# The context side of a second cross-attention, moved into the dispatch and the combination of the expert layer

**Profile.** The page is one execution under the profiler, slowest core; times in us unless marked ns, Lnnn a source line. Parts: engine busy times, 40 slices in busy tenths (PEclk is TensorE's granted clock), DMA queues, the critical chain, the costliest instruction groups (busy, mean ns, idle before and its releaser), DMA issues. The chain is left out here.

```text
span 3278.0 us, 46920 instructions
## 1 busy us (share of the span) xinstructions
PE 2415.4 (74%) x15636; PEld 1784.1 (54%) x15636; DVE 1921.3 (59%) x4641; ACT 1235.8 (38%) x3099; POOL 832.0 (25%) x809
## 2 busy tenths in 40 slices
PE   5877599999959970899999602333328999999962
PEld 3555366666647760799999602323225666666642
DVE  5666678888858863000000158999875555555559
ACT  1222277777734440222222104555423443344321
POOL 1000166666634436000000152222101111111112
PEclk9999799999979985899999855565659999999985
DMA  2000100000031014112221320000010000000001
GB/s 67 1 0 0 36 31 29 30 30 28 24 121 72 32 40 141 33 60 65 68 77 59 79 80 0 0 0 1 0 41 20 20 15 18 19 19 14 18 7 45
DMA packets 113039, 118.02 MB, mean 36 GB/s; under 512 B 26668, under 2 KB 104307, under 8 KB 112036
## 3 DMA queue, kind: packets, MB, share of 16 engines
q1 hardware_dynamic: 107172, 103.84, 10.5%
q0 software_dynamic: 5760, 12.87, 1.3%
HBM read 78.07 MB, written 36.76 MB: 35 GB/s over the span
## 5 line engine op out<-in xcount | busy, mean ns | idle before, releaser
L1513 DVE COPY ex_y<-ex_ps_y 112x512 f32<-112x512 f32 x40 | 27.7, 692 | 563.9 <-PE ex_ps_y L1480 563.9
L1480 PE MATMUL ex_ps_y<-moe_w,ex_hT 128*112 128x256 f32 x1280 | 282.9, 379 | 0.0
L844 ACT ACTIVATE ca_es<-ca_scores,ca_nm 125x112 f32<-125x112 f32 x1024 | 258.2, 403 | 35.3 <-DVE ca_nm L703 35.2
L1470 PE MATMUL ex_ps_h<-ex_xT,moe_w 128*128 128x224 f32 x1280 | 251.1, 355 | 1.1 <-ACT ex_xT L1494 1.1
L1480 PEld LDWEIGHTS ex_ps_y<-moe_w,ex_hT 128*112 128x112 f32 x1280 | 223.3, 177 | 46.8
L1470 PEld LDWEIGHTS ex_ps_h<-ex_xT,moe_w 128*128 128x128 f32 x1280 | 244.0, 192 | 4.4 <-ACT ex_xT L1494 1.5
L1502 ACT ACTIVATE ex_hT<-ex_ps_h 128x448 f32<-128x448 f32 x160 | 87.1, 544 | 407.9 <-PE ex_ps_h L1470 407.9
L703 DVE TENSOR_REDUCE ca_nm<-ca_scores 125x8 f32<-125x896 f32 x192 | 199.1, 1077 | 59.1 <-PE ca_scores L792 59.0
L1910 PE MATMUL gr_ps_q<-ident_bf,gr_qb 112*128 112x112 bf16 x64 | 8.9, 293 | 293.1 <-DVE gr_qb L1809 293.1
L905 POOL TENSOR_TENSOR ca_folded<-ca_es 125x896 f32<-125x896 f32 x96 | 200.2, 2085 | 38.0 <-ACT ca_es L844 31.7
L1542 POOL DMA_INDIRECT co_rows<-expert_out,moe_batch_slots x64 | 63.5, 993 | 573.2 <-PEq L1522 554.0
(11 more groups left out here) (433 smaller groups left out, 5825.8 us busy)
## 6 DMA issues: line engine op xcount, KB each, us to landing
moe_w<-L_ffn_moe_w SPq DMA_DIRECT2D x16, 1024.0 KB
ca_ct<-ctx SPq DMA_DIRECT2D x32, 375.0 KB
lc_ct<-ctx SPq DMA_DIRECT2D x32, 375.0 KB
expert_in<-ma_zeros SPq DMA_DIRECT2D x7, 1280.0 KB
ex_xr<-expert_in SPq DMA_DIRECT2D x40, 224.0 KB, 2.7
expert_out<-ex_y SPq DMA_DIRECT2D x40, 224.0 KB, 2.4
rows_a_x<-x SPq DMA_DIRECT2D x8, 448.0 KB, 10.8
x<-rows_a_x SPq DMA_DIRECT2D x32, 112.0 KB
```

The lines of the kernel that those rows point to most:

```text
L844: last = nc.scalar.activation(es[:, t, a * S:(a + 1) * S], ps_s[0:TN, 2 * i + h // 4, h % 4 * S:(h % 4 + 1) * S], ACT.Exp, bias=nm[:, t, a ...
L1470: last = nc.tensor.matmul(ps_h[h][:, j * R2:(j + 1) * R2], w1s[:, p // PER, i, f * P:(f + 1) * P], xT[:, p % 2, i], start=i == 0, stop=i = ...
L1480: last = nc.tensor.matmul(ps_y[p % 2][0:S, b * D:(b + 1) * D], hT[:, p % 2, f, b * S:(b + 1) * S], w2s[:, p // PER, f], start=f == 0, stop ...
```

**Old kernel.**

| | us |
|---|---|
| median of 3 runs (lowest, highest) | 3274.42 (3273.78, 3275.42) |
| time of the profiled execution | 3279.92 |
| its span | 3278.0 |
| TensorE, VectorE, ScalarE, GpSimd busy | 2415.4, 1921.3, 1235.8, 832.0 |
| routing and dispatch, in the trace from 1221 to 1322 | 101 |
| experts, 1322 to 1873 | 551 |
| combination, 1873 to 1960 | 87 |
| gated recurrence, 1960 to 2463 with the statistics behind it | 503 |
| second cross-attention, 2463 to 3180 | 717 |
| int8 projection, 3180 to 3278 | 98 |

**Reference program.**

```python
x = x + L0_attn(layernorm(x));  x = x + L0_xattn(layernorm(x), ctx)
x = x + L0_ffn(layernorm(x))          # attention over tokens, then 8 experts, top 2, capacity 1120
x = x + L1_attn(layernorm(x))         # gated recurrence with ternary weights
x = x + L1_xattn(layernorm(x), ctx)   # below
x = x + L1_ffn(layernorm(x))          # int8 projection

def L1_xattn(x, context, Wq, Wkv, null_kv, ...):
    q = layer_norm(x @ Wq, ln_q_g, ln_q_b)
    k, v = split(context @ Wkv)                       # 375 x 512 each
    q, k, v = heads of 64, with null_kv put ahead of k and v
    q = softmax(q, axis=-1) * 8.0
    k = softmax(k, axis=2)                            # over the 376 rows
    ctx = einsum('bhnd,bhne->bhde', k, v)             # the context side: 8 blocks of 64x64 per batch
    out = layer_norm(einsum('bhnd,bhde->bhne', q, ctx), ...)
    return out @ Wout
```

**Change tried.** The context side of the second cross-attention leaves its stage. A new class makes it for one batch per step, with six PSUM banks of its own, and writes the 64x64 blocks, already scaled, to memory. Batches 0 to 15 are made in a stage that joins routing and dispatch, batches 16 to 31 in the combination; both pipelines are written out in full, without a loop. In the joined stage VectorE does routing first, then in each step the maxima of one batch and a part of the rounding of the ternary weights. ScalarE's queue issues the context loads and the stores of the blocks. The cross-attention that is left works on pairs of batches with seven lags, loads the blocks from memory, and normalizes queries and outputs on ScalarE with one chain of small VectorE operations for both. In the expert layer's attention, two engines take the transposed probabilities later in their order.

```diff
-            pipeline(pe, NT, [(scores, 7), (transposed, 5), (weighted, 9), (probs, 8), (logits, 16), (project, 5), (route_t, 15),
+            pipeline(pe, NT, [(scores, 7), (transposed, 5), (weighted, 9), (logits, 16), (project, 5), (probs, 8), (route_t, 15),
                               (output, 9)], 4)
...
-            pipeline(act, NT, [(copy_t, 5), (copy_a, 9), (exps, 7), (copy_p, 8), (copy_qk, 5), (copy_l, 16), (copy_x, 15)], 4)
...
+class Beside:
...
+    ORDER = ("E0", "E1", "E2", "A0", "A1", "C0", "K0", "K1", "K2", "K3", "V0", "V1", "V2")
+    SIX = {"E0": 0, "E1": 1, "E2": 2, "A0": 3, "A1": 4, "C0": 5, "K0": 0, "K1": 1, "K2": 2, "K3": 3, "V0": 4, "V1": 5, "V2": 0}
+    LAG = {"E": 2, "A": 0, "C": 2, "K": 1, "V": 1}
+    PER = {"A": 2, "K": 4, "V": 3, "E": 3, "C": 1}
...
+    def bank(self, p, kind, i):
+        if self.wide:
+            return self.banks[self.SIX[f"{kind}{i}"]]
+        return self.banks[(len(self.ORDER) * (p + self.LAG[kind]) + self.ORDER.index(f"{kind}{i}")) % 2]
...
+    def fetch(self, eng):
+        def fn(k, p):
+            self.after(k, p, eng, self.t_made, 2, 2)
+            eng.dma_start(self.keys.ct[:, self.slot(p)], self.keys.ctx[self.batch(k, p)].rearrange("(c t) n -> t c n", c=TC)).then_inc(self.ready[self.slot(p)], 16)
+        return fn
...
+    def transposed(self, pe):
+        def fn(k, p):
+            K = self.keys
+            pe.wait_ge(self.ready[self.slot(p)], 16 * (self.turn(k, p) + 1))
+            self.after(k, p, pe, self.t_copied, 2)
+            for i in range(DC):
+                if not self.wide:
+                    self.part(k, p, pe, self.e_copied, "E", -2, i + 1)
+                elif i == 0:
+                    self.part(k, p, pe, self.k_read, "K", -2, 3)
+                else:
+                    self.part(k, p, pe, self.v_copied, "V", -2, 0)
+                for t in range(TC):
+                    last = self.nc.tensor.transpose(self.bank(p, "A", i)[:, t * TN:(t + 1) * TN], K.ct[:, self.slot(p), t, i * P:(i + 1) * P],
+                                                    K.c["ident"][0:TN, 0:TN])
+                last.then_inc(self.t_made, 1)
+        return fn
+    def key(self, pe, *chunks):
+        def fn(k, p):
+            K = self.keys
+            pe.wait_ge(self.t_copied, 2 * self.n(k, p) + 2)
+            for o in chunks:
+                if self.wide and o < 3:
+                    self.part(k, p, pe, self.e_copied, "E", -1, o)
+                elif self.wide:
+                    self.part(k, p, pe, self.t_copied, "A", 1, 0)
+                elif o == 0:
+                    self.part(k, p, pe, self.t_copied, "A", 1, 1)
+                elif o == 1:
+                    self.part(k, p, pe, self.cx_read, "C", -1, 0)
+                else:
+                    self.part(k, p, pe, self.k_read, "K", 0, o - 2)
+                ps = self.bank(p, "K", o)
+                for i in range(DC):
+                    self.nc.tensor.matmul(ps[:, 0:T], K.wkv[:, i, o * P:(o + 1) * P], K.cT[:, self.slot(p), i], start=i == 0, stop=False,
+                                          skip_group_check=True)
+                self.nc.tensor.matmul(ps[:, T:T + 1], K.nk[:], K.c["ones"][0:1, 0:1], start=False, stop=True,
+                                      skip_group_check=True).then_inc(self.k_made, 1)
+        return fn
+    def value(self, pe, *chunks):
+        def fn(k, p):
+            K = self.keys
+            pe.wait_ge(self.t_copied, 2 * self.n(k, p) + 2)
+            for t in chunks:
+                if self.wide and t == 0:
+                    self.part(k, p, pe, self.t_copied, "A", 1, 1)
+                elif self.wide and t == 1:
+                    self.part(k, p, pe, self.cx_read, "C", -1, 0)
+                elif self.wide:
+                    self.part(k, p, pe, self.k_read, "K", 0, 0)
+                elif t < 2:
+                    self.part(k, p, pe, self.k_read, "K", 0, t + 2)
+                else:
+                    self.part(k, p, pe, self.v_copied, "V", 0, 0)
+                for i in range(DC):
+                    last = self.nc.tensor.matmul(self.bank(p, "V", t)[0:TN, :], K.cT[:, self.slot(p), i, t * TN:(t + 1) * TN],
+                                                 K.wkv[:, i, K.HD:2 * K.HD], start=i == 0, stop=i == DC - 1)
+                last.then_inc(self.v_made, 1)
+        return fn
+    def exps_t(self, pe, *chunks):
+        def fn(k, p):
+            K = self.keys
+            pe.wait_ge(self.k_read, 4 * self.n(k, p) + 4)
+            for t in chunks:
+                hi = TN + (t == TC - 1)
+                if t == 0:
+                    self.part(k, p, pe, self.v_copied, "V", 0, 2 if self.wide else 1)
+                elif not self.wide and t == 1:
+                    self.part(k, p, pe, self.v_copied, "V", 0, 2)
+                elif not self.wide:
+                    self.part(k, p, pe, self.e_copied, "E", 0, 0)
+                for i in range(K.HC):
+                    last = self.nc.tensor.transpose(self.bank(p, "E", t)[0:hi, i * P:(i + 1) * P], K.eT[:, i, t * TN:t * TN + hi], K.c["ident"][:])
+                last.then_inc(self.e_made, 1)
+        return fn
+    def context(self, pe):
+        def fn(k, p):
+            K = self.keys
+            pe.wait_ge(self.e_copied, 3 * self.n(k, p) + 3)
+            pe.wait_ge(self.v_copied, 3 * self.n(k, p) + 3)
+            if not self.wide:
+                self.part(k, p, pe, self.t_copied, "A", 2, 0)
+            for i in range(K.HC):
+                for t in range(TC):
+                    hi = TN + (t == TC - 1)
+                    last = self.nc.tensor.matmul(self.bank(p, "C", 0)[:, i * P:(i + 1) * P], K.eK[0:hi, t, i * P:(i + 1) * P],
+                                                 K.vs[0:hi, t, i * P:(i + 1) * P], start=t == 0, stop=t == TC - 1)
+            last.then_inc(self.cx_made, 1)
+        return fn
+    def copy_t(self, act):
+        def fn(k, p):
+            K = self.keys
+            self.after(k, p, act, self.v_made, 3, 2)
+            for i in range(DC):
+                act.wait_ge(self.t_made, 2 * self.n(k, p) + i + 1)
+                self.nc.scalar.activation(K.cT[:, self.slot(p), i], self.bank(p, "A", i)[:, 0:T], ACT.Copy).then_inc(self.t_copied, 1)
+        return fn
+    def exps(self, act, *chunks):
+        def fn(k, p):
+            K = self.keys
+            if chunks[0] == 0:
+                self.after(k, p, act, self.e_made, 3)
+                self.after(k, p, act, self.cx_read, 1, 2)
+            for o in chunks:
+                act.wait_ge(self.low_done, 4 * self.n(k, p) + o + 1)
+                self.nc.scalar.activation(K.eT[:, o], self.bank(p, "K", o)[:, 0:K.KT], ACT.Exp, bias=K.low[:, o:o + 1],
+                                          accum_out=K.ksum[:, self.slot(p), o:o + 1]).then_inc(self.k_read, 1)
+        return fn
...
+    def copy_v(self, act, *chunks):
+        def fn(k, p):
+            K = self.keys
+            if chunks[0] == 0:
+                self.after(k, p, act, self.cx_made, 1)
+            for t in chunks:
+                act.wait_ge(self.v_made, 3 * self.n(k, p) + t + 1)
+                self.nc.scalar.activation(K.vs[0:TN, t], self.bank(p, "V", t)[0:TN, :], ACT.Copy).then_inc(self.v_copied, 1)
+        return fn
...
+    def lows(self, dve, *chunks):
+        def fn(k, p):
+            K = self.keys
+            for o in chunks:
+                dve.wait_ge(self.k_made, 4 * self.n(k, p) + o + 1)
+                self.after(k, p, dve, self.k_read, 4)
+                self.nc.vector.tensor_reduce(K.low[:, o:o + 1], self.bank(p, "K", o)[:, 0:K.KT], AX.X, ALU.max, negate=True).then_inc(self.low_done, 1)
+        return fn
...
+def dispatch(nc, lg, rows, slots, gates, of_batch, xin, w, w1s, w2s, ternary, keys, count, c):
...
+        side = Beside(keys, own, "di_ck_", True, 0, count, count)
...
         def _(pe):
-            pe.wait_ge(tot_done, 1)
-            nc.tensor.matmul(offs[:], c["before"][:], cum[:, NT - 1], start=True, stop=True).then_inc(offs_done, 1)
+            def offsets(k, p):
+                if p == 0:
+                    pe.wait_ge(tot_done, 1)
+                    nc.tensor.matmul(offs[:], c["before"][:], cum[:, NT - 1], start=True, stop=True).then_inc(offs_done, 1)
+            def totals(k, p):
+                if p in (1, 3):
+                    ternary.total(pe, p // 2)
+            side.have_weights(pe)
+            pipeline(pe, count, [(side.exps_t(pe, 0, 1, 2), 2), (side.transposed(pe), 0), (side.context(pe), 2), (offsets, 0),
+                                 (side.key(pe, 0, 1, 2, 3), 1), (side.value(pe, 0, 1, 2), 1), (totals, 0)], count)
         @block.scalar
         def _(act):
-            act.wait_ge(ready, 1)
-            nc.scalar.activation(ex[:], lg[:], ACT.Exp).then_inc(exp_done, 1)
+            def shifted_exps(k, p):
+                if p == 0:
+                    act.wait_ge(ready, 1)
```

(181 more changed lines are left out.)

515 lines of the change are left out of this document (230 added, 285 removed).

**Estimate beforehand.** Before the change, TensorE was taken to bound the second cross-attention and DMA the dispatch and combination. Terms -430 + 244 + 238 - 5 gave about +47 us; forecast 3318 us, range 3235 to 3395.

**Outcome.** Run time went up by 5.2%.

| | us |
|---|---|
| before, median of 3 (lowest, highest) | 3274.42 (3273.78, 3275.42) |
| after, median of 3 (lowest, highest) | 3443.70 (3441.73, 3449.18) |
| ratio, 95% interval | 1.0516 (1.0501 to 1.0531) |
| profiled execution after, and its span | 3441.73, 3440.0 |

A forecast was written before the change was run, and what follows sets the result against it.

The forecast's parts named there:

- what is left of the second cross-attention: Second cross-attention without its context side: sixteen steps of 14 us plus fill, drain and start, 285 us in place of 717.
- the new order in the first attention: First attention of the expert layer: the reordering may give back 5 us.
- TensorE would become the bound of dispatch and combination: Dispatch and combination, DMA-bound before: TensorE becomes the bound; dispatch from 101 to about 345 us, combination from 87 to about 325.
- the load would be waited for in each step: Dispatch and combination: the context load, issued when the step begins, lands in 4 us, so 2.5 us of waiting.
- the length of one batch's step: Dispatch and combination: a step of about 19.6 us for one batch, 314 us for sixteen.
- wait for the context load: Each step of dispatch and combination: 2.5 us, from a 375 KB load scaled to 4 us.
- transposes and context matmuls behind it: Each step of dispatch and combination: TensorE's work on the loaded context, 3.7 us, forecast at full clock.
- keys: Each step of dispatch and combination: TensorE's matmuls for the keys, 5.2 us, the null key's matmuls not counted.
- values, exponentials' transposes, wait for the last copy: Each step of dispatch and combination: 8.2 us together, with about 1 us for the last value copy.
- The strongest counter-case of the forecast: Dispatch and combination: loads land in time, steps cost 17 us, 80 us less, about 3240 us; faster was given 0.30.

**Why the prediction was right in direction and wrong in size.**

The main cause of the measured 169 us is that each batch's context load is issued in the very step in which TensorE needs it. With nothing changed but the place of that issue in ScalarE's order, one step earlier, the kernel took 3276.7 us in place of 3443.7 and was level with the kernel before (ratio 1.0007, 0.9997 to 1.0017). The waits for the load make about 126 of those 167 us, and the matmuls behind them, which ran at a lower clock, about 41.

The prediction said 3318 us, +44 (the terms of its sum give +47), with a range to 3395. Point by point:

- That what is left of the second cross-attention would run in 285 us in place of 717: it took 282. The trace agrees with the terms, TensorE at 13 us of work for a pair of batches in a step of 13.8; no run tested that it is the bound, and VectorE is busy 12.4 us of the same step.
- That the new order in the first attention would give back 5 us: alone in the kernel before it gave 14.
- That TensorE would become the bound of dispatch and combination, and that the load would be waited for in each step: right in mechanism. The stages came to 408 and 402 us, where 345 and 325 were forecast.
- The step of the forecast that failed is the length of one batch's step in these two stages, said to be 19.6 us and measured at 23.7 in the mean of the 28 steps that have its full form. Those make about 115 of the 140 us by which the two stages passed the forecast. The other 25 lie in their starts and ends, where TensorE waits 57 us in all for the first two loads of each. Against these stand the first attention (12 us better than forecast), the gated recurrence (8) and the cross-attention (3). With the 7 us between medians and profiled executions and the 3 between the forecast and its own sum, this makes the miss of 126. The terms of the step, the forecast's worked out from its figures and from the TensorE groups of the kernel before, the measured ones as means of the 28 steps:

| in one step, us | forecast | measured |
|---|---|---|
| wait for the context load | 2.5 | 4.1 |
| transposes and context matmuls behind it | 3.7 | 4.9 |
| keys | 5.2 | 7.0, null key included |
| values, exponentials' transposes, wait for the last copy | 8.2 | 7.7 |

The wait was sized from a 224 KB load that lands in 2.7 us, scaled to 4 us for 375 KB; the transposes in fact start 5.7 to 6.8 us after the issue in the steps of dispatch. The trace of the kernel before has the same load, where its transposes start 5.9 us after the issue. The Trainium skill's page "DMA: Bandwidth & Descriptors", in its section on the anatomy of one DMA, gives a fixed 2.0 us and bytes over 436 GB/s for transfers issued from GpSimd, by which 375 KB would take an estimated 2.9 us; the 5.7 to 6.8 us of this trace, counted to the start of the first reader, differ, for a load in 1 KB pieces that ScalarE issues, with the scatter beside it or not, and the measurement decides. The same page of the Trainium skill, in its rules for kernel authors, says to issue a DMA early and to wait for it late; the run with the load one step earlier agrees, with 167 us.

The second term was forecast at full clock. Behind 26 of the 28 waits, of 3.6 to 5.4 us, TensorE's granted clock averages 0.58 to 0.69 over about 5 us, so part of it runs at the lower of its two levels (1.2 GHz, where 2.4 is full). The 24 context matmuls take 3.6 to 4.5 us there, and 2.94 where the wait is gone and the clock is granted in full. The Trainium skill's page "TensorE: Matmul & The Clock Gate", in the section on oscillation in real kernels, tells of a loop whose wait for a DMA lets the clock fall in every tile; this trace shows that in 26 of 28 steps. In the other two, behind waits of 3.87 and 3.72 us, the clock stayed at 1.00 and the context matmuls took 2.85 us.

The third was in the diff and was not counted: four matmuls of one column per batch for the null key, which the kernel before had as small VectorE and ScalarE operations. With them left out the changed kernel took 52 us less, and with the loads one step earlier as well it took 3210.1 us (both kernels leave the null key out of the maximum and the sum, so they compute another result and only measure the cost).

The strongest counter-case of the forecast, loads that land in time and steps of 17 us for about 3240 us, did not hold for the changed kernel. Once its loads were issued in time it came near: 3276.7 us with steps of 18.35, of which leaving out the null key's matmuls took 2.03.

Why is the change no gain even then? TensorE's work did not shrink. The context side is 516 us of it before, 489 for values, keys, context and the transposes of the exponentials, and the transposes of ctx,

```profile
L2277 PE MATMUL lc_ps_ab<-ident,lc_ct 125*128 125x125 f32 x192 | 26.5, 274 | 15.8 <-DMA lc_ct<-ctx 15.8
```

and the two stages that took it in lasted 187 us together. With the load in time they last 326 and 321 us, 460 more. In that trace the cross-attention returns 436, what lies up to the end of the first attention 21, the gated recurrence with the statistics behind it 9 and the experts 2, so it comes out level. The new order alone, in the kernel before, gave 14 us; why the recurrence is shorter was not tested.

**What to carry to other kernels.**

When work is moved beside other work, write down for every load of the new loop in which step it is issued and in which it is first used; an issue that stands behind the last operation of the step before puts its landing time into the step, but for what the waiting engine can do meanwhile (here 4.1 of about 6 us stayed), although two buffers are there. Price a step by all of its instructions, the one-column matmuls too, and take a load's landing time from a load of that size and shape (here the kernel before had it, at 5.9 us), or give it a wide range. A stage can only hide as much as it idles: 516 us of one engine's work do not fit beside 187 us.

**What the runs showed of the hardware that was not expected.**

- A wait of about 4 us on TensorE mostly costs more than itself. The granted clock still reads 1.00 in the window of a 4.20 us wait and 0.67 in the 5.17 us behind it. The clock was lower behind the wait in 26 of 28 steps; in the other two, behind waits of 3.87 and 3.72 us, the clock stayed at 1.00. In dispatch the transposes and context matmuls behind the waits cost 81.5 us, and 61.4 with the loads in time.
- With less work between two waits the matmuls behind them were slower: without the null key's matmuls those of dispatch cost 89.3 us in place of 81.5, and those of the combination 91.7 in place of 82.7, with waits of the same length. No run varied that work further.
- A 1x1 fp32 matmul with 128 columns of weights is far from free. With the loads one step earlier, taking four of them out of a step shortened it from 18.35 to 16.32 us, 0.51 us for each, although the trace puts only 24.2 us of busy time on all 64 of the stage, 0.38 us for each; the keys' matmuls around them became shorter too (97.3 to 84.4 us), and whether they waited for the small ones or the trace splits the time wrongly stays open.
- A load of 375 KB over 125 partitions in 1 KB pieces had its first reader start 5.7 to 6.8 us after the issue, where one of 224 KB lands in 2.8, and in the stretch looked at the 16 DMA engines were busy for only 28 to 34% of the time meanwhile. The cause was not looked for.
